# Context blocks of steps 3 to 7: 128-byte loads and 32x32 transposes on VectorE instead of TensorE transposes

## What was changed

For steps 0 to 2 nothing changes. For steps 3 to 7 the context goes into the same `cnat` buffer in another arrangement: for each 128-column block `j` and each quarter `q` of it, one transfer places a 32-row by 32-column square of each of the 8 batches on partitions 32q to 32q+31, in runs of 32 values (128 bytes). VectorE then transposes the 32x32 squares, one instruction for each `bb`, into the PSUM bank that the TensorE transposes had filled, and ScalarE waits for VectorE's semaphore. TensorE skips these transposes. The order of banks is unchanged. The loads of step `n` stay in slot `4(n-1)`, before `load_natural` and `load_toep` as before, now after `load_down` and `load_gate_up`.

```diff
@@ -42,8 +42,9 @@
     D_W = CHUNKS * 512
     WNAT = 4
     ACC_STEPS = 5
+    QUARTERS = P // STEP_ROWS
     ROW_INC = 16 * BLOCK_BATCHES
-    assert (LB, STEPS, BB, DIAG, GROUPS) == (4, 8, 2, 4, 8)
+    assert (LB, STEPS, BB, DIAG, GROUPS, STEP_ROWS, QUARTERS) == (4, 8, 2, 4, 8, 32, BLOCK_BATCHES)
     PARTS = ((0, 0), (0, 1), (1, 0))
 
 
@@ -162,6 +163,8 @@
         h_var = sem("h_var")
         h_rstd = sem("h_rstd")
         h_normed = sem("h_normed")
+        squares_loaded = sem("squares_loaded")
+        c_turned = sem("c_turned")
         c_evac = sem("c_evac")
         q_evac = sem("q_evac")
         kv_ready = sem("kv_ready")
@@ -200,6 +203,17 @@
         def batch_of(block, b):
             return block[b * STEP_ROWS:(b + 1) * STEP_ROWS, :]
 
+
+
+        squares = cnat[:, :, :].rearrange("p c l -> p (c l)").rearrange("p (j b i) -> p j b i", j=LB, b=B)
+
+        def quarter_of(j, q):
+            return squares[q * STEP_ROWS:(q + 1) * STEP_ROWS, j, :, :]
+
+        def quarter_rows(n, j, q):
+            return bass.AP(tensor=ctx.tensor, offset=ctx.offset + n * STEP_ROWS * L + j * P + q * STEP_ROWS,
+                           ap=[[L, STEP_ROWS], [S * L, B], [1, STEP_ROWS]])
+
         def acc_of(n, bb):
             at = (n % ACC_STEPS * BB + bb) * L
             return acc[:, at:at + L]
@@ -362,8 +376,19 @@
         def t_bank(*key):
             return T_BANK + t_at[key] % 2
 
+        def turned(kind, n):
+
+            return kind == "c" and n > TILE_STEPS
+
+        t_counts = {key: sum(not turned(*k[:2]) for k in t_order[:i + 1]) for key, i in t_at.items()}
+
         def t_done(*key):
-            return t_at[key] + 1
+
+            assert not turned(*key[:2])
+            return t_counts[key]
+
+        def c_turned_at(n, bb):
+            return (n - TILE_STEPS - 1) * BB + bb + 1
 
         def t_release(kind, n, b):
 
@@ -387,10 +412,20 @@
 
         @block.sync
         def _(sp):
+            def load_squares(n):
+                if turned("c", n - 1):
+                    sp.wait_ge(c_turned, c_turned_at(n - 1, BB - 1))
+                else:
+                    sp.wait_ge(t_ready, t_done("c", n - 1, BB - 1))
+                for j in range(LB):
+                    for q in range(QUARTERS):
+                        sp.dma_start(quarter_of(j, q), quarter_rows(n, j, q)).then_inc(squares_loaded, 16)
+                if n < ACC_STEPS:
+                    load_x(n)
+
             def load_rows(n):
                 for bb in range(BB):
-                    if n > 0:
-                        sp.wait_ge(t_ready, t_done("c", n - 1, bb))
+                    sp.wait_ge(t_ready, t_done("c", n - 1, bb))
                     for b in range(BLOCK_BATCHES):
                         sp.dma_start(batch_of(cnat[:, bb, :], b), batch_rows(ctx, n, bb, b)).then_inc(c_loaded[bb], 16)
                 if 1 < n < ACC_STEPS:
@@ -479,11 +514,13 @@
 
             for s in range(SLOTS + 1):
                 p = s - LAG
-                if s % STEP_HEADS == 0 and s // STEP_HEADS + 1 < STEPS:
+                if s % STEP_HEADS == 0 and s // STEP_HEADS + 1 <= TILE_STEPS:
                     load_rows(s // STEP_HEADS + 1)
                 if pass_of(s) is not None and first_of[PASSES[p][0]] == p:
                     load_down(PASSES[p][0])
                     load_gate_up(PASSES[p][0] + 1)
+                if s % STEP_HEADS == 0 and TILE_STEPS <= s // STEP_HEADS < STEPS - 1:
+                    load_squares(s // STEP_HEADS + 1)
                 for e in prepared(s, 0):
                     load_natural(w_at[e] + WNAT)
                 if s + 2 < H:
@@ -609,7 +646,10 @@
             def evac_c(n):
                 wait(act, kv_ready, n * STEP_HEADS)
                 for bb in range(BB):
-                    act.wait_ge(t_ready, t_done("c", n, bb))
+                    if turned("c", n):
+                        act.wait_ge(c_turned, c_turned_at(n, bb))
+                    else:
+                        act.wait_ge(t_ready, t_done("c", n, bb))
                     src = ps[:, t_bank("c", n, bb), :].rearrange("p (j a i) -> p j a i", j=LB, i=HD)
                     dst = cT[:, :].rearrange("p (j c a w) -> p j c a w", j=LB, c=BB, w=CW)[:, :, bb, :, :]
                     nc.scalar.activation(dst[:, :, :, 0:HD], src, ACT.Copy)
@@ -781,6 +821,15 @@
                                         _pattern(q, [(sq, JB), (DIAG, 2), (1, DIAG)], DIAG),
                                         ALU.mult).then_inc(multiplied, 1)
 
+            def turn_c(n):
+                dve.wait_ge(squares_loaded, 16 * LB * QUARTERS * (n - TILE_STEPS))
+                for bb in range(BB):
+
+                    dve.wait_ge(*t_release(*t_order[t_at["c", n, bb] - 2]))
+                    nc.vector.transpose(bank3(t_bank("c", n, bb), P).rearrange("p j (b i) -> p j b i", i=STEP_ROWS),
+                                        squares[:, :, bb * BLOCK_BATCHES:(bb + 1) * BLOCK_BATCHES, :]
+                                        ).then_inc(c_turned, 1)
+
             def reduce(g):
                 n, k = divmod(g, STEP_HEADS)
                 dve.wait_ge(multiplied, 3 * (g + 1))
@@ -911,6 +960,8 @@
                     query_deviation(averaged(s))
                 for e in prepared(s, 1):
                     split_w(*e)
+                if context_of(s) is not None and turned("c", context_of(s)):
+                    turn_c(context_of(s))
                 if post_of(s) is not None and not behind:
                     normalise_hidden(post_of(s))
                 if multiplied_in(s) is not None:
@@ -967,6 +1018,11 @@
 
             def transpose_c(n):
                 for bb in range(BB):
+                    if turned("c", n):
+
+                        assert t_order[len(issued)] == ("c", n, bb)
+                        issued.append(("c", n, bb))
+                        continue
                     if n == 0 and bb > 0:
                         warm(2)
                     pe.wait_ge(c_loaded[bb], ROW_INC * (n + 1))
```

## The program it belongs to

```python
q = layernorm(x)
kv = einsum('bhil,bhjl->bijhl', ctx, ctx)             # products of rows within a head
y = irfft(rfft(kv, 2 * L) * rfft(ssm_kernel, 2 * L))[..., :L]   # causal convolution along L
o = einsum('bijhl,bhil->bjhl', y + kv * D, q)
x = x + o
gate, up = split(layernorm(x) @ w_gate_up.T)           # 512 -> 2 x 2048
x = x + (silu(gate) * up) @ w_down.T                   # 2048 -> 512
```

## The kernel as it stood

| | |
|---|---|
| time, median of 3 runs (us) | 734.69 (733.54 to 735.7) |
| profiled execution (us) | 733.6 |
| its span (us) | 731.8 |
| granted TensorE clock, share of full | 0.999 |
| TensorE busy | 718.6 us, 98% |
| VectorE busy | 405.6 us, 55% |
| ScalarE busy | 245.1 us, 33% |
| chain that ended last, TensorE's share | 94% |
| DMA packets, bytes | 55197, 139.43 MB |
| packets under 512 B | 7568 |

### Profiler output for the unedited kernel

One profiled execution on the slowest core, in us unless ns is written; L12 is line 12 of the kernel. 1 busy time (PEld: TensorE's weight loads), 2 busy tenths in 40 slices (PEclk: granted clock), 3 DMA queues, 4 the chain that ended last, 5 costly groups with the idle time before them and its releaser, 6 DMA issues.

```text
span 731.8 us, 9225 instructions
## 1 busy us (share of the span) xinstructions
PE 718.6 (98%) x3340; PEld 590.0 (81%) x3340; DVE 405.6 (55%) x514; ACT 245.1 (33%) x694; POOL 234.6 (32%) x196
## 2 busy tenths in 40 slices
PE   8998999999999999999999999999999999999997
PEld 7776888888888878888888888888888888888885
DVE  5987866686666755557565645747454532222222
ACT  5666454434434323332333332333232111111110
POOL 2433343342433334333433424442341111111120
PEclk9999999999999999999999999999999999999999
DMA  5443766856676687573447547644554455455532
GB/s 165 130 110 101 241 245 241 276 180 237 227 268 181 220 270 232 210 255 125 159 141 224 191 180 222 227 132 125 198 184 172 173 201 201 173 200 217 213 117 58
DMA packets 55197, 139.43 MB, mean 191 GB/s; under 512 B 7568, under 2 KB 27280, under 8 KB 46960
## 3 DMA queue, kind: packets, MB, share of 16 engines
q1 hardware_dynamic: 49872, 112.81, 46.7%
q10 hardware_dynamic: 5280, 26.02, 9.3%
HBM read 109.25 MB, written 29.56 MB: 190 GB/s over the span
## 4 chain that ended last, share of the span: by engine, by line
PE 94%; SPq 2%; DVE 2%; DMA 1%; ACT 1%; issue 0%; DVEq 0%; ACTq 0%
PE ps L1067 48%; PE ps L1088 23%; PE ps L1018 12%; PE ps L954 6%; PE ps L1006 5%; DMA toep<-kpad 1%; DVE acc L865 0%; SPq L405 0%; SPq L395 0%; SPq L466 0%; PE ps L1110 0%; DMA kpad<-prod 0%; DVE oT L792 0%; DVE prod L770 0%; DVE hT_lo L843 0%
## 5 line engine op out<-in xcount | busy, mean ns | idle before, releaser
L1067 PE MATMUL ps<-hT_hi,gu_hi 128*128 128x512 f32 x512 | 213.1, 416 | 0.5 <-DVE hT_lo L843 0.5
L558 POOL TENSOR_TENSOR a_lo<-a_full,a_hi 128x512 fp32r<-128x512 f32 x64 | 82.8, 1293 | 371.1 <-ACT a_hi L655 371.1
L1067 PE MATMUL ps<-hT_hi,gu_lo 128*128 128x512 f32 x512 | 200.4, 392 | 0.0
L1067 PE MATMUL ps<-hT_lo,gu_hi 128*128 128x512 f32 x512 | 199.8, 390 | 0.0
L865 DVE TENSOR_TENSOR acc<-ps,acc 128x512 f32<-128x512 f32 x128 | 88.1, 688 | 101.6 <-PE ps L1088 98.5
L856 DVE TENSOR_TENSOR a_full<-ps,a_full 128x512 f32<-128x512 f32 x64 | 44.3, 692 | 162.3 <-PE ps L1067 162.3
L1067 PEld LDWEIGHTS ps<-hT_hi,gu_hi 128*128 128x128 f32 x512 | 96.2, 188 | 21.3 <-DVE hT_lo L843 1.2
L1067 PEld LDWEIGHTS ps<-hT_lo,gu_hi 128*128 128x128 f32 x512 | 96.3, 188 | 20.5
L1067 PEld LDWEIGHTS ps<-hT_hi,gu_lo 128*128 128x128 f32 x512 | 96.1, 188 | 20.7
L1088 PE MATMUL ps<-d_hi,a_hi 128*128 128x512 f32 x248 | 102.1, 412 | 0.0
L596 ACT ACTIVATE ysb<-ps 128x256 f32<-128x256 f32 x128 | 49.8, 389 | 149.2 <-PE ps L1018 126.1
(11 more groups left out here) (77 smaller groups left out, 767.2 us busy)
## 6 DMA issues: line engine op xcount, KB each, us to landing
gu_hi<-gu_parts SPq DMA_DIRECT2D x24, 1024.0 KB, 6.4
gu_lo<-gu_parts SPq DMA_DIRECT2D x24, 1024.0 KB, 8.8
d_hi<-d_parts SPq DMA_DIRECT2D x24, 512.0 KB, 3.5
d_lo<-d_parts SPq DMA_DIRECT2D x24, 512.0 KB, 4.5
wnat<-in_L_ffn_w_gate_up SPq DMA_DIRECT2D x32, 256.0 KB, 3.9
gu_parts<-gu_hi ACTq DMA_DIRECT2D x8, 1024.0 KB, 3.9
gu_parts<-gu_lo ACTq DMA_DIRECT2D x8, 1024.0 KB, 6.7
toep<-kpad SPq DMA_DIRECT2D x22, 192.0 KB, 2.8
```

The lines of the kernel that those rows point to most:

```text
L558: nc.gpsimd.tensor_tensor(lo, a_full[:, c, 0:columns(p)], hi.bitcast(F32), ALU.subtract).then_inc(a_split, 1)
L1067: ins = nc.tensor.matmul(ps[:, UP_BANK if up else GATE_BANK, 0:columns(p)], w_gu[w % 2][a][:, at:at + P], hT_cols(b, steps[0], 0, columns( ...
```

## Timing with the edit

About level: a run takes 0.38% less time than it did.

The changed kernel takes 730.82 us (median of 6 runs, 729.93 to 732.62) against 733.73 us before, measured again (6 runs, 733.54 to 735.7): ratio 0.9962, 95% interval 0.9952 to 0.9971. It is faster, by 2.9 us between the medians. Single runs of both kernels are some 1 to 2 us longer where their mean granted clock is 0.996 or 0.997 instead of 0.998 to 1.000, so that medians and traces can differ by about 1 us. Its profiled execution took 730.21 us with a span of 728.4 us, 3.4 us less than the span before.

A forecast was written before the change was run, and what follows sets the result against it. The prediction took TensorE to bound the kernel: 734.7 us, minus 4.2 for the transposes leaving its queue, plus 0.3 lost to the loads, gives 730.8 us, with a range from 729.3 to 738.5.

The forecast's parts named there:

- TensorE's queue sets the time: Whole kernel: TensorE busy 98% of the span with 94% of the wait chain, so work leaving its queue mid-run shortens the run.
- eight transposes cost 0.85 us a step: TensorE, steps 3 to 7: removing eight transposes a step saves 0.85 us each, 4.2 us in all.
- the forecast's own two terms, 0.80 and 0.08: TensorE at step 7: 0.80 us for a step's eight transposes and about 0.08 us of switching.
- VectorE's ten instructions hide: VectorE, steps 3 to 7: ten 512-element instructions, 1.4 us a step or even double, fit beside its 55% busy, off the chain.
- ScalarE's copy: ScalarE after the transposes: its copy comes about 1 us later; the bank is not asked for again for some 4 us.
- the loads cost a few tenths of a microsecond: Context loads, steps 3 to 7: 16 transfers of 128-byte runs expected to hide, losing a few tenths, 0.3 us in the sum.
- SyncE's idle time at 158 to 166 us: SyncE's queue: a gap from 158.3 to 166.2 us to issue the new loads, with data wanted two slots, about 45 us, later.
- 4096 short packets take 14 to 28 us of the queue a step: DMA queue: 4096 packets a step at most 7 ns each over all engines, half if pairs share; estimated 14 to 28 us.
- late tiles behind the small packets are the way to slower: Weight and Toeplitz tiles reach TensorE 2 us late or more in each of five steps, about 740 us; slower by over 0.3%: 0.19.

## Afterwards

### Why the prediction held, and which of its terms was off

The change takes 40 transposes of TensorE out of the order of steps 3 to 7, loads the context in 128-byte runs and lets VectorE turn the squares. The measured outcome, 730.82 us against 733.73 (ratio 0.9962, 0.9952 to 0.9971), is the difference of two things: 4.3 us of TensorE's queue gained, and 1.07 us lost in one place where the new loads make a pair of weight tiles late.

- **That TensorE's queue sets the time, and eight transposes cost 0.85 us a step: right.** With the matmuls of both traces aligned, the lead grows by 0.88 us at each of the five steps, 4.3 us in all against the 4.2 forecast (the forecast's own two terms, 0.80 and 0.08, add up to 0.88). With the new loads alone and TensorE's transposes kept, nothing was gained (734.92 us, ratio 1.0012, 1.0003 to 1.0021). With loads of the old form and VectorE's transposes the whole gain was there in the trace, 4.3 us; that kernel took 730.16 us (ratio 0.9944, 0.9928 to 0.996), and its profiled execution lost 1.3 us of the gain to a fall of TensorE's clock at 62 us. Eight transposes cost the distance between starts, 0.10 us each, and a little switching, and not the 0.27 us each of their records, which would have promised 11 us.
- **That VectorE's ten instructions hide: right.** They take 0.70 us each, 1.3 us a step against 1.4 forecast; no wait of TensorE ends on them. ScalarE's copy comes 1.5 us later beside TensorE's sequence at step 7, against about 1 forecast, at no cost.
- **That the loads cost a few tenths of a microsecond: mis-sized, 1.07 us.** The forecast looked for SyncE's idle time at 158 to 166 us, in a slot in which no context is loaded, and put the price on the short packets. Step 3's loads stand at the start of slot 8, where the idle time was 6.2 us (73.0 to 79.2), and the changed loads and what follows them took 7.3 us more of SyncE. So the two w_down tiles of slot 9, issued 6.6 us before their use, went out 1.03 us late, and they landed 1.9 and 1.8 us late, behind a Toeplitz tile that now met 2 MB of stores from ScalarE's queue; TensorE waited for them at 85.5 us. With step 3's squares sent at the end of slot 9 instead, the wait was gone, TensorE's sequence ended 4.26 us ahead of the kernel before in place of 3.28, and the kernel took 729.31 us (ratio 0.9931, 0.9919 to 0.9944). That the place of these loads makes the loss is shown by this; the part of the stores is read from the traces and was not varied.
- **That 4096 short packets take 14 to 28 us of the queue a step: wrong by far.** It was worked out from the landing time of w_down tiles, which holds what lies ahead of them on the DMA engines: before the change the pair of slot 9 landed at 84.55 and 85.37 us, right behind 2 MB of stores that landed at 83.7. In the packet records of the changed kernel a 128-byte packet takes 13 ns (median of 20,480); 256 of them on each of 16 engines are 3.3 us a step. A 2 KB packet takes 84 ns, a 512-byte one 27 ns, so that the short ones move 9.8 bytes a nanosecond against 24 and 19. The Trainium skill (DMA: Bandwidth & Descriptors, Specifications) gives 512 bytes as the smallest transfer that runs at line rate; the trace agrees for the 128-byte packets, at 0.40 of the rate of 2 KB ones, while 512-byte ones reach 0.78 of it. What delayed the w_down pair was SyncE's time to issue 16 transfers and then the stores in the engines, not the short packets, which had all landed by 74.3 us.
- **That late tiles behind the small packets are the way to slower: right about late tiles, in one step of five, and wrong about what holds them up.** At step 4 a w_down pair went out 4.4 us later than before and still landed ahead of its use. At step 5 the 16 transfers took SyncE 18.7 us behind 2 MB of weights, without a wait of TensorE, since what follows them is wanted two slots on.

The point of 730.8 us came out within 0.1 us of the measured median by luck, as two errors offset each other: it started from 734.7 us, where the kernel before measured 733.7 in the longer comparison, and it charged 0.3 us where 1.07 were lost.

### What to carry to other kernels

On a saturated TensorE, price an instruction by the distance between starts around it: here eight transposes gave back 0.88 us, a little over the 0.79 between their starts, though their records add up to 2.2 us. When loads are cut into more and shorter transfers, add up the issue time on the queue that sends them and hold it against that queue's idle time at the very slot. Then ask which transfer behind it has the least time between issue and use, and what another queue sends in the meantime. Where there is such a transfer, the finer loads belong behind it.

### What the runs showed of the hardware

- Sixteen context transfers took SyncE 8.43 us with 128-byte runs, 7.63 us with 2 KB runs, and 18.72 us behind 2 MB of weight loads. While 2 MB of stores from ScalarE's queue kept the DMA engines full (share 1.02 and 1.03), a Toeplitz part took SyncE 1.15 us to issue in place of 0.35.
- VectorE's transpose of 128x512 float32 in 32x32 squares, from a strided source in SBUF into a PSUM bank, took 0.70 us, as long as its other passes over 128x512 that read PSUM (0.69).
- In two of the six traces TensorE's granted clock was at the lower of its two levels (0.50, which is 1.2 GHz) from 62.5 to 65.8 and from 62.1 to 65.3 us, behind a stretch from 57 to 62 us in which TensorE was busy for 2.9 and 3.0 of 5 us; in the others the clock stayed at 1.00 (2.4 GHz) behind the same stretch, busy for 3.0 to 3.4 us. It cost 1.3 and 1.0 us.
